# A two-layer block on one core: buffer and queue of the second layer's rows, the slots of the fills, and the place of the modulation vectors

## The diff under test

1. Half 0's row transposes, route and count come 3, 2 and 2 steps later, the first expert product one step earlier; the sigmoid and weight work moves to n = 134, and in the bank order the last outputs come ahead of count and spread.
2. The second layer's modulation matrix is loaded with the first loads, into memory of its own, and its vectors are computed at n = -1 on TensorE (banks 1 and 3), n = 1, 3 and 5 on VectorE.
3. Half 1's fills come 2 to 3 slots later, state half 0's up to 2 slots earlier.
4. A buffer `xn_r` of eight tiles holds the second layer's expert rows. ScalarE issues their stores. State half 1 goes ahead of half 0's rows in each engine's list; half 0's second statistics are taken together with half 1's first. GpSimd's `shifted_rows(1)` waits for `normalise`.

More of the change, by code:

```diff
@@ L154, in bank_plan @@
             take("spread", 0)
[L155 to L158, removed]
     return order, at, needed, first_unit, whole_head
@@ L618, in input_high, with normalise_rows @@
                 nc.scalar.activation(hT_hi[:, kc, 512 * h:512 * h + 512], hT_h[:, kc, :], ACT.Copy).then_inc(h_hi, 1)
-            def normalise_rows(k, tiles):
-                act.wait_ge(shift_ready, k + 1)
+            rows1 = rows1_d.rearrange("(t p) d -> p t d", p=P)
+            def store_rows(h, act_count):
[3 more added lines that the diff above has]
+                act.dma_start(rows1[:, 4 * h:4 * h + 4, :], xn_r[:, 4 * h:4 * h + 4, :]).then_inc(rows_stored, 16)
+            def normalise_rows(shifts, tiles, last=False):
+                act.wait_ge(shift_ready, shifts)
                 for t in tiles:
-                    nc.scalar.activation(xn_h[:, t % 4, :], x[:, t, :], ACT.Identity, bias=shift[:, t:t + 1],
+                    nc.scalar.activation(xn_r[:, t, :] if last else xn_h[:, t % 4, :], x[:, t, :], ACT.Identity, bias=shift[:, t:t + 1],
                                          scale=rs_y[:, t:t + 1]).then_inc(rows_normed, 1)
@@ L1107, in _ @@
                     norm_part(*chain)
+                rows = ps[:, 1, :].rearrange("p (r d) -> p r d", r=2)
+                if n == 1:
[3 more added lines that the diff above has]
+                    link(nc.vector.tensor_scalar(gates[:, 2:4, :], rows, 0.0, 2.0, ALU.is_ge, ALU.mult))
+                if n == 3:
+                    link(nc.vector.tensor_scalar(gates[:, 2:4, :], gates[:, 2:4, :], -1.0, None, ALU.add))
+                    nc.vector.tensor_tensor(gabs[:], rows, gates[:, 2:4, :], ALU.mult).then_inc(mod_copied, 1)
+                if n == 5:
+                    dve.wait_ge(mod_copied, 2)
+                    nc.vector.scalar_tensor_tensor(gates[:, 2:4, :], gabs[:], 0.25, gates[:, 2:4, :], ALU.max,
+                                                   ALU.mult).then_inc(gates1_ready, 1)
                 if n == 121:
@@ L1189, in state_added @@
                 link(ins)
-            rows = ps[:, SUMS[1] + 1, :].rearrange("p (r d) -> p r d", r=2)
-            sign, size = [zT[:, i, :].rearrange("p (r d) -> p r d", r=2) for i in range(2)]
             for u in range(UNITS):
@@ L1221, in _ @@
                 if u == 16:
-                    link(nc.vector.tensor_scalar(sign, sign, -1.0, None, ALU.add))
-                    link(nc.vector.tensor_tensor(size, rows, sign, ALU.mult))
-                if u == 17:
                     dve.wait_ge(ssm_loaded, 80)
                     nc.vector.tensor_scalar(opd[:], svec[:, 1:1 + KC], 1.0, None, ALU.add)
-                    nc.vector.scalar_tensor_tensor(gates[:, 2:4, :], size, 0.25, sign, ALU.max,
-                                                   ALU.mult).then_inc(gates1_ready, 1)
-                    dve.wait_ge(gates1_ready, 1)
@@ L1283, in _ @@
             shifts(tiles_of(1))
-            normalise(xt, xn_h, (4, 5))
+            normalise(xt, xn_r, (4, 5))
             dve.wait_ge(logits_done, 4)
@@ L1407, in transpose_input, with transpose_rows @@
                         ins.then_inc(ln_transposed, 1)
-            def transpose_rows(kc, bank):
+            def transpose_rows(rows, t0, kc, bank):
                 for t in range(HT):
-                    ins = nc.tensor.transpose(ps[:, bank, t * P:(t + 1) * P], xn_h[:, t, kc * P:(kc + 1) * P], ident[:])
+                    ins = nc.tensor.transpose(ps[:, bank, t * P:(t + 1) * P], rows[:, t0 + t, kc * P:(kc + 1) * P],
+                                              ident[:])
                 ins.then_inc(ln_transposed, 1)
@@ L1636, in _ @@
                         pe.wait_ge(rows_normed, 4)
-                        transpose_rows(index, bank)
+                        transpose_rows(xn_h, 0, index, bank)
                     elif kind == "route":
```

111 lines of the change are left out of this document (52 added, 59 removed).

## The computation

```
layer 0:  h = norm(x)*(1+ca)+sa;  x += ga * attention(h)     # 16 heads, 4 key heads, causal
          h = norm(x)*(1+cb)+sb;  x += gb * (shared(h) + routed(h))   # 64 experts of 32, 6 per token, 128 places each
layer 1:  h = norm(x)*(1+ca)+sa;  x += ga * state_space(h)   # scan over tokens, then a norm with weights
          h = norm(x)*(1+cb)+sb;  x += gb * experts(h)       # 8 experts of 512, 2 per token
```

## Baseline

| | us |
|---|---|
| median of 3 runs | 931.58 (924.52 to 932.99) |
| profiled execution | 933.74 |
| its span, first to last instruction | 930.8 |

### Profiler output for the unedited kernel

How to read it: one execution, slowest core, us unless ns; L and a number is a source line. 1 busy time by engine, 2 the same in 40 slices (tenths; PEclk the granted TensorE clock), 3 DMA queues, 4 the chain that set the end, 5 groups by cost and what they waited for, 6 DMA issues and landing times.

```text
span 930.8 us, 13496 instructions
## 1 busy us (share of the span) xinstructions
PE 789.8 (85%) x4594; PEld 645.8 (69%) x4594; DVE 586.4 (63%) x1346; ACT 444.7 (48%) x975; POOL 248.8 (27%) x180
## 2 busy tenths in 40 slices
PE   4787999989999899998997889999973326999992
PEld 4576788877888778887886787788863123666661
DVE  5547768677686776867785679688892453333333
ACT  3356757657576575766674254246331112333320
POOL 1005201151011610113202356467631003333310
PEclk9979999999999999999999989999995657999997
DMA  4000000100001000002000555456418101111104
GB/s 180 1 14 22 1 1 1 35 24 2 1 1 35 24 1 1 2 1 72 6 1 18 138 179 177 132 159 181 153 38 343 42 23 38 42 44 42 45 13 135
DMA packets 22258, 55.08 MB, mean 59 GB/s; under 512 B 2893, under 2 KB 8398, under 8 KB 21040
## 3 DMA queue, kind: packets, MB, share of 16 engines
q1 hardware_dynamic: 18784, 47.79, 15.4%
q0 software_dynamic: 2208, 5.12, 1.9%
q10 hardware_dynamic: 1200, 1.31, 0.5%
HBM read 49.76 MB, written 5.37 MB: 59 GB/s over the span
## 4 chain that ended last, share of the span: by engine, by line
PE 62%; DVE 24%; DMA 6%; ACT 4%; issue 3%; SPq 1%; POOL 0%; DVEq 0%; POOLq 0%; ACTq 0%
PE ps L1396 12%; PE ps L1397 11%; PE ps L1398 11%; PE ps L1764 9%; PE ps L1503 5%; PE ps L1782 4%; DVE fc L1139 3%; DVE mx L974 2%; DMA wbc<-combine 2%; DMA rows<-xn_h 2%; DVE pT_lo L988 2%; DVE hid_lo L1144 2%; DVE fb L1128 2%; DVE fa L1125 1%; PE ps L1628 1%
## 5 line engine op out<-in xcount | busy, mean ns | idle before, releaser
L680 ACT ACTIVATE prob<-ps,negb,rqs 128x128 f32<-128x128 f32 (+7 forms) x128 | 106.7, 833 | 67.9 <-DVE negb L979 67.1
L669 ACT ACTIVATE pT_hi<-ps 128x512 fp32r<-128x512 f32 (+1 forms) x192 | 88.6, 490 | 60.3 <-PE ps L1503 53.8
L490 POOL TENSOR_TENSOR oT_lo<-o_f,oT_hi 128x512 fp32r<-128x512 f32 x32 | 41.3, 1290 | 284.7 <-ACT oT_hi L755 284.7
L974 DVE TENSOR_REDUCE mx<-ps 128x1 f32<-128x128 f32 (+7 forms) x128 | 96.5, 754 | 22.6 <-PE ps L1495 21.1
L988 DVE TENSOR_TENSOR pT_lo<-ps,pT_hi 128x512 fp32r<-128x512 f32 (+1 forms) x192 | 99.9, 548 | 1.2 <-ACT pT_hi L669 1.1
L1764 PE MATMUL ps<-wgu,xgT 128*128 x184 | 88.3, 604 | 1.0 <-ACT xgT L825 1.0
L1396 PE MATMUL ps<-pT_hi,v_hi 128*128 128x512 f32 x192 | 73.7, 384 | 15.3 <-DVE pT_lo L988 15.3
L1503 PE MATMUL ps<-ident,prob 128*128 128x128 f32 x576 | 85.9, 275 | 0.6 <-DVE qT_lo L1008 0.4
L515 POOL TENSOR_TENSOR w_sp<-w_raw,w_sp 128x768 fp32r<-128x768 f32 x34 | 65.6, 1930 | 56.6 <-ACT w_sp L655 56.6
L1396 PE MATMUL ps<-kT_hi,qT_hi 128*128 128x512 f32 (+1 forms) x192 | 69.9, 364 | 5.4 <-ACT prob L680 3.6
L1398 PE MATMUL ps<-pT_hi,v_lo 128*128 128x512 f32 x192 | 66.8, 348 | 0.0
(11 more groups left out here) (250 smaller groups left out, 2035.9 us busy)
## 6 DMA issues: line engine op xcount, KB each, us to landing
w_raw<-in_ffn SPq DMA_DIRECT2D x34, 384.0 KB, 4.2
wbc<-combine SPq DMA_DIRECT2D x32, 256.0 KB
wgu<-in_gate_up SPq DMA_DIRECT2D x8, 1024.0 KB, 11.6
wdn<-in_down SPq DMA_DIRECT2D x8, 512.0 KB, 7.3
wqkv_raw<-in_w_attn SPq DMA_DIRECT2D x4, 768.0 KB, 4.2
wo_raw<-in_w_out SPq DMA_DIRECT2D x4, 512.0 KB, 3.2
wmod_t<-in_wmod SPq DMA_DIRECT2D x1, 1536.0 KB, 17.9
x<-in_x ACTq DMA_DIRECT2D x1, 1024.0 KB, 7.1
```

Of the source, the lines that this page charges most:

```text
L490: nc.gpsimd.tensor_tensor(oT_lo[:, m % HPG, :], o_f[:], oT_hi[:, m % HPG, :], ALU.subtract).then_inc(oT_lo_done, 1)
L669: nc.scalar.activation(pT_hi[:, unit % NUNITS, 0:nb, qi * P:(qi + 1) * P], ps[:, ROTATING[place % 3], 0:nb * P].rearrange("p (j t) -> p j ...
L680: nc.scalar.activation(prob[:, n % 3, 0:w], ps[:, pair:pair + 2, :].rearrange("p b k -> p (b k)")[:, 0:w], ACT.Exp, bias=negb[:, n % 2:n % ...
L974: nc.vector.reduce_max(mx[:, i:i + 1], ps[:, pair:pair + 2, :].rearrange("p b k -> p (b k)")[:, 0:w], AX.X).then_inc(row_max, 1)
```

## Forecast, written ahead of the run

TensorE was taken to hold 62% of the chain of waits, VectorE 24%, DMA 6%. The parts summed to -33.0 us, taking the profiled 933.74 to 900.7 and the median 931.58 to 899 us; stated range 888 to 911.

## Measured

New time over old: 0.9632, so faster.

Four runs of the changed kernel gave a median of 897.94 us (892.69 to 898.56), four of the kernel before 932.29 (924.52 to 935.25): a ratio of 0.9632, 95% interval 0.9563 to 0.9701. The forecast was 899, its range 888 to 911. The profiled execution took 898.56 us with a span of 895.3 (933.74 and 930.8 before).

A forecast was written before the change was run, and what follows sets the result against it.

The forecast's parts named there:

- Part 1: Chain between the layers, state half 1 to second router: the store wait goes, x_b moves, small costs added; -17.7 us.
- Rival E: Between the layers: ScalarE stands at its store's issue or modulation behind it does, wait not taken away; 913 to 916 us, 5%.
- Parts 2 to 4: First expert layer: its end -2.4, modulation vectors out of slot 14 -6.9, later fills -4.0, transposes in slot 5 +1.0 us.
- part 2: End of first expert layer: last two down-projections wait 2.15 and 2.79 us for VectorE's half 0 statistics; -2.4 us.
- Rival A: Expert slots: VectorE becomes the bound, so part of the gain goes; 908 us, 15%.
- Rival D: Second half's combine rows come late, slot 18 being the first reader; some 5 us, 904 us, 8%.
- F: First expert layer: waits spread over its slots, TensorE works at 1.2 GHz between them; slower than before, 3%.
- Part 5: Attention's last steps to slot 4: reordered end of attention and half 1's fill two slots later; -5.5 us (-2 to -8).
- Part 6: Attention's prologue takes on the modulation vectors: TensorE's 40 records and three full-width VectorE steps; +2.5 us.
- Rival C: Attention's prologue: TensorE's clock is kept up, granted clock 1.00 from 50 us on; -2 instead of +2.5, 894 us, 8%.
- Rival B: Prologue's records run at 1.2 GHz and VectorE's steps delay the first heads; +9 instead of +2.5, 905.5 us, 8%.

The follow-up runs named there:

- e2: Kernel before with only the separate buffer for the second layer's expert rows, SP's queue kept: last down-projection to first token block 56.04 us (before 73.80), whole run 915.44.
- e4: Changed kernel without GpSimd's wait for VectorE's normalisation, x_b at once: last down-projection to first token block 57.96 us instead of 55.63, whole run 893.70.
- e1: Changed kernel with its two row stores back on SP behind the 1 MB loads, buffer kept: last down-projection to token block 54.79 us instead of 55.63, whole run 889.89.
- e5: Kernel before with only the second layer's modulation vectors moved to attention's prologue: fifth up-projection to last down-projection 152.09 us (before 159.21), whole run 927.11.
- e6: Changed kernel with half 1's six fills back in their old slots: attention's last mask to fifth up-projection 46.96 us instead of 42.75, whole run 903.00.
- e7: Changed kernel with attention's last ten steps in the old order: last mask to fifth up-projection 46.79 us instead of 42.75, whole run 895.60.
- e8: Changed kernel with VectorE's three modulation steps at attention steps 13 to 15 instead of 1, 3, 5: first scores to last mask 444.38 us, whole run 893.54.
- e3: Kernel before with only ScalarE issuing the row stores, single buffer kept: last down-projection to first token block 56.09 us (before 73.80), whole run 914.62.

## Review

### Why the prediction was right, part by part

**Part 1** (-17.7, measured -18.2): right in its mechanism and nearly in each size. The buffer alone gave 17.8 (e2; forecast 17.9), x_b's place 2.3 (e4; 2.0), ScalarE's issues cost 0.8 (e1; 0.5). What it did not see is that the queue alone would have done as much. Rival E fell with the first row of the timeline.

**Parts 2 to 4** (-12.3, measured -12.7): the modulation vectors were worth 7.1 us and up (e5; 6.9 and the marks' 1.1 forecast), the later fills 2.7 to 3.5 net (e6; 4.0 - 1.0). Of part 2's two waits, 4.94 us in sum, 3.06 are left (1.32 and 1.74 at the last two down-projections), so -1.9 there instead of -2.4. That the sum came out within 0.4 is partly luck: the code of before takes 159.2 to 163.6 us in this stretch, by what its waits do to the clock. Rival A fell: VectorE is at 31.30 of 33.00 us in a like stretch, yet TensorE waited only 3.5 us for the hidden layer in all the slots from 536 us on. Rival D fell: no combine row is awaited at slot 18. F fell with the granted clock, 1.00 there:

```profile
643.00:676.00 33.00, 32.51 (x191) 28.43 (x189) 31.30 (x62) 13.52 (x22) 16.85 (x11) 1.00 0.35 111
```

**Part 5** (-5.5, measured -8.2) holds the only term of the sum that was clearly mis-sized. Half 1's fill in slot 3 was forecast at 1.5, as the time until the hidden layer's low part would release TensorE; e6 measured 4.2. With the rest moved forward, that fill still waits 2.44 us, of which 0.38 is left without it. Its transposes then hold the down-projection back for 1.14 us, and the down-projection runs at clock 0.50 behind the wait, 2.71 us instead of 1.71: 2.06 + 1.14 + 1.00 = 4.2. The forecast had counted part of the wait alone. It charged the transposes to slot 5 (+1.0; they took 1.04) without taking them out of slot 3, and it left the clock out. The order of attention's end was forecast at 4.0 and measured at 4.0 (e7). That is in part luck: the wait for the count and the one for GpSimd were not in the forecast, they nearly cancel, and the output rows moved by 3.4 us instead of 2.

**Part 6** (+2.5, measured +2.76): right in sum, with its two halves near 1.3 each, but not in its make-up. VectorE's early steps cost 2.4 us (e8), more than the forecast's 0 to 2, and a higher clock than before gave part of it back. Rival C's sign, clock 1.00 from 50 us on, is not in the changed kernel's profile, which has 0.93, 0.88 and 0.61. It is in e1, which runs the same code here. These are e1 and then e3, which started equally early without the records:

```profile
48.00:52.00 4.00, 3.61 (x22) 2.93 (x22) 1.72 (x5) 2.80 (x13) 0.00 (x0) 1.00 0.01 2
```
```profile
48.00:52.00 4.00, 4.00 (x17) 3.33 (x16) 1.28 (x5) 1.75 (x6) 0.00 (x0) 0.59 0.01 2
```

Yet e1's two stretches take 1.8 us more than e3's, not the 2 us less that C gave: the clock came and the steps used it up. So part 6 was 1.8 or 2.8 by execution, and that it met 2.5 so closely is partly luck. Rival B's mark, first scores after 52 us, was missed by half a microsecond (51.48).

The errors were -0.5, -0.4, -2.7 and +0.3 us, and +0.8 in the second expert layer, which the forecast left alone. With the start's -0.1 they add up to -2.6 beside -33.0. In the second expert layer it is the clock: it rises 5.7 us behind the first token block before and 7.3 us behind it after. The stretch from 5.7 to 7.2 us behind it, before and after:

```profile
780.50:782.00 1.50, 1.50 (x5) 0.70 (x5) 0.69 (x1) 1.02 (x3) 0.00 (x0) 1.00 0.00 0
```
```profile
744.10:745.60 1.50, 1.50 (x3) 0.58 (x3) 0.69 (x1) 1.02 (x3) 0.00 (x0) 0.50 0.00 0
```

In all thirteen profiles this last stretch is 135.7 us plus half of the time until that rise.

### What to carry to other kernels

A wait can be a conjunction, here of one buffer and a place in a queue. Name both, for here either change ended it and the second bought nothing. When a fill moves out of a stalled slot, count its wait, its own length and what the wait does to the clock behind it, not the difference between two releases. Compare kernels from mark to mark rather than by whole runs: here the first 30 us alone differ by 3 us between runs of the same code.

### What the runs showed of the hardware

TensorE's clock explains what no wait does in several stretches of this kernel, and what TensorE did ahead of a stretch went with it. Behind transposes the state's output product ran at 1.00 (2.4 GHz, 1.98 us), behind a gap of 1.45 us at 0.52 (1.2 GHz, 3.82 us). Behind one-column records without a gap the clock fell to its lower level in the prologue of all ten kernels that have them there (0.50 in the kernel after), and to 0.51 in slot 14 of the kernel before, but not in slot 14 of e2, where the eight products behind them took 1.97 us at 1.00; why not is open. At the start the table reads clock 1.00 in both executions while the same eight products took 3.76 and 1.97 us; there only the durations show it. A store of 512 KB took 3.1 us ahead of 8 MB of loads; issued 7.7 us behind the first of them it took 15.6 us in another queue and 17.4 in theirs (e1), and issued 3.9 us behind it, in theirs, 22.9 (e2). A VectorE step of 0.17 or 0.42 us that met a GpSimd instruction of 2.34 to 2.37 us took 2.20, 2.30 (e4) and 2.31 us (e8).
